# The recurrent stage as one block of 64 steps, with a new order in the gating stage and thirty products that nothing reads

**Profile.** How to read it: one execution, slowest core, us unless ns; L and a number is a source line. 1 busy time by engine, 2 the same in 40 slices (tenths; PEclk the granted TensorE clock), 3 DMA queues, 4 the chain that set the end, 5 groups by cost and what they waited for, 6 DMA issues and landing times. The chain is left out here.

```text
span 2213.5 us, 41489 instructions
## 1 busy us (share of the span) xinstructions
PE 1819.8 (82%) x15824; PEld 1296.9 (59%) x15824; DVE 1530.4 (69%) x3314; ACT 1007.2 (46%) x1964; POOL 770.3 (35%) x491
## 2 busy tenths in 40 slices
PE   2577887778888689974599799999999559999997
PEld 1345556456656568863377487777878434454543
DVE  3678878877876444556411599999998458888863
ACT  1565766766766344421111344444444224544442
POOL 0554754844844200033300466666565100000000
PEclk9868778787577799975555899999999769999999
DMA  2110110110111070000111000000000000000000
GB/s 74 46 46 6 42 47 6 42 46 4 44 55 31 6 199 1 1 1 15 38 40 37 15 7 5 7 6 7 7 4 2 6 10 5 15 10 10 11 5 10
DMA packets 91849, 53.49 MB, mean 24 GB/s; under 512 B 19941, under 2 KB 87045, under 8 KB 91655
## 3 DMA queue, kind: packets, MB, share of 16 engines
q1 hardware_dynamic: 89608, 46.65, 7.7%
q0 software_dynamic: 2048, 4.20, 0.7%
HBM read 25.21 MB, written 25.62 MB: 23 GB/s over the span
## 5 line engine op out<-in xcount | busy, mean ns | idle before, releaser
L2508 ACT ACTIVATE arena<-upper_banks 128x512 f32<-128x512 f32 x128 | 75.9, 593 | 162.3 <-PE upper_banks L2468 160.7
L3019 ACT ACTIVATE arena<-lower_banks,moe_b 128x512 f32<-128x512 f32 x128 | 87.9, 687 | 135.5 <-PE lower_banks L3009 125.9
L465 ACT ACTIVATE arena<-upper_banks 128x512 f32<-128x512 f32 x192 | 107.4, 593 | 78.9 <-PE upper_banks L436 48.4
L578 POOL TENSOR_TENSOR score_mha<-score_mha,row_max_mha 128x1024 f32<-128x1024 f32 x64 | 121.5, 1903 | 51.7 <-DVE row_max_mha L516 51.7
L436 PE MATMUL upper_banks<-ident,score_mha 128*128 128x128 f32 x512 | 108.5, 360 | 27.9 <-ACT score_mha L562 14.0
L2424 POOL TENSOR_TENSOR arena<-arena,fw_g 128x1024 f32<-128x1024 f32 x32 | 103.6, 3236 | 70.4 <-DVE arena L2411 70.4
L3035 PE MATMUL upper_banks<-arena,moe_w 128*128 128x512 f32 x256 | 124.5, 595 | 0.0
L3009 PE MATMUL lower_banks<-c_xT,moe_w 128*128 128x512 f32 x256 | 123.1, 598 | 0.0
L2438 POOL TENSOR_TENSOR arena<-arena 128x1024 f32<-128x1024 f32 x32 | 103.4, 3231 | 51.0 <-DVE arena L2433 51.0
L3028 DVE TENSOR_TENSOR arena<-arena,lower_banks 128x512 f32<-128x512 f32 x128 | 86.7, 683 | 49.5 <-ACT arena L3019 47.8
L436 PEld LDWEIGHTS upper_banks<-ident,score_mha 128*128 128x128 f32 x512 | 78.0, 183 | 66.3 <-issue 33.8
(11 more groups left out here) (488 smaller groups left out, 5158.3 us busy)
## 6 DMA issues: line engine op xcount, KB each, us to landing
routed_rows<-zero_row SPq DMA_DIRECT2D x9, 2048.0 KB, 9.5
ctx_cur<-in_ctx_dram SPq DMA_DIRECT2D x16, 256.0 KB, 2.9
arena<-routed_rows SPq DMA_DIRECT2D x39, 64.0 KB, 1.8
expert_rows<-arena SPq DMA_DIRECT2D x39, 64.0 KB, 1.5
moe_w<-in_L_ffn_W_dram SPq DMA_DIRECT2D x2, 1024.0 KB
out_dram<-arena SPq DMA_DIRECT2D x8, 256.0 KB, 2.3
arena<-in_mask_Bx1x1xS_ff_dram SPq DMA_DIRECT2D x16, 64.0 KB, 2.7
arena<-in_L_ffn_W_dram SPq DMA_DIRECT2D x8, 128.0 KB
```

What stands on the lines that cost most here:

```text
L465: nc.scalar.activation(PT[:, 4 * half:4 * half + 4, :], pair[2][:, 512 * half:512 * half + 512].rearrange("k (p q) -> k p q", p=4), ACT.Copy)\
L578: nc.gpsimd.tensor_tensor(sc, sc, bcast(row_max[stream][:, u % ring[stream], :], 2, SEQ), ALU.subtract)\
L3019: nc.scalar.activation(plan.hid[:, e % plan.ring, c, :], bank(i % 2), ACT.Relu, bias=w["moe1_b1"][:, e, c:c + 1])\
```

**Old kernel.**

- time, median of 3 runs: 2221.81 us
- profiled execution: time: 2215.1 us
- profiled execution: span: 2213.5 us
- TensorE busy: 1819.8 us (82%)
- VectorE busy: 1530.4 us (69%)
- ScalarE busy: 1007.2 us (46%)
- GpSimd busy: 770.3 us (35%)
- mean granted clock of TensorE, share of full speed: 0.841
- matmul of 512 columns, float32, of the last stage (L3035), mean of 256: 595 ns

**Computes.**

```python
def _lstm(inp, w, b):
    def step(carry, xt):
        c, hdd = carry
        g = jnp.concatenate([xt, hdd], axis=-1) @ w + b
        i, j, f, o = jnp.split(g, 4, axis=-1)
        new_c = jax.nn.sigmoid(f) * c + jax.nn.sigmoid(i) * jnp.tanh(j)
        new_h = jax.nn.sigmoid(o) * jnp.tanh(new_c)
        return ((new_c, new_h), new_h)
    _, hs = jax.lax.scan(step, init, inp.transpose(1, 0, 2))
hiddens = _lstm(jnp.concatenate([x, c], axis=-1), lstm_w, lstm_b)
hiddens = jax.nn.relu(hiddens @ ffn_w1 + ffn_b1) @ ffn_w2 + ffn_b2
...
# the experts, on x + hiddens, normalized
logits = (x @ w_red) @ wg_n.T
gates = jax.nn.softmax(logits, axis=1)
scores, idx = jnp.max(gates, axis=1), jnp.argmax(gates, axis=1)
h = gelu(x @ W1[idx] + b1[idx])
o = (h @ W2[idx] + b2[idx]) * scores
```

**Patch.** The 64 steps become one block. The clearing of the state, the first projection and the last four feed-forward slots are in that block, the clearing of two bias tiles moves to GpSimd in it, and SyncE waits for the weights at its end. In the gating stage TensorE turns the hidden states of the next group before the logits of this one, and GpSimd copies one group further ahead. Between the gating and the expert tiles TensorE multiplies thirty times into a bank that nothing reads (`unread_products`).

```diff
-        with ExitStack() as sems:
-            S = Signals(nc, sems)
-            with nc.Block() as block:
-                @block.vector
-                def _(dve):
-                    for tag in ("moe0", "moe1"):
-                        nc.vector.memset(w[tag + "_b2"][:, :], 0.0).then_inc(S["cleared"], 1)
-                    nc.vector.memset(h[:, :], 0.0).then_inc(S["cleared"], 1)
-                    nc.vector.memset(c[:, :], 0.0).then_inc(S["cleared"], 1)
-            finish_phase(nc, S)
-
...
+        def fed_at(k):
+
+            n, slot = k // FEED - 1, k % FEED
+            return n, slot, FEED * n
+
+        with ExitStack() as sems:
+            S = Signals(nc, sems)
             with nc.Block() as block:
                 @block.tensor
                 def _(pe):
                     for slot in range(FEED):
                         project_tensor(slot, 0, 0)
-            finish_phase(nc, S)
-
-        def lstm_steps(S, first, with_loads, is_last):
-
-            feed_at = feeds(not with_loads)
-            with nc.Block() as block:
-                @block.tensor
-                def _(pe):
-                    for k in range(LSTM_UNROLL):
+                    for k in range(SEQ):
                         if k >= 1:
                             pe.wait_ge(S["h"], k)
+                        else:
+                            pe.wait_ge(S["state_cleared"], 2)
                         for j in PE_GATES:
                             nc.tensor.matmul(gate_home(j, k // FEED, k % FEED * BATCH, BATCH), lstm_wh[:, j * C:(j + 1) * C],
                                              h[:, :], start=False, stop=True, skip_group_check=True)\
                                 .then_inc(S["gates"], 1)
-                        if not is_last or k // FEED + 1 < LSTM_UNROLL // FEED:
-                            project_tensor(k % FEED, k // FEED + 1, first + (k // FEED + 1) * FEED)
-                        if k in feed_at:
-                            n, slot, offset = feed_at[k]
-                            if slot == 0 and offset >= 0:
-                                pe.wait_ge(S["h_stored"], offset + FEED)
-                                if with_loads and offset == 0:
+                        if k // FEED + 1 < SEQ // FEED:
+                            project_tensor(k % FEED, k // FEED + 1, (k // FEED + 1) * FEED)
...
+                    pe.wait_ge(S["h_stored"], SEQ)
+                    for slot in range(FEED):
+                        feed_tensor(pe, S, SEQ // FEED - 1, slot, SEQ - FEED)
 
                 @block.vector
                 def _(dve):
...
+                    for slot in range(FEED):
+                        feed_vector(dve, S, SEQ // FEED - 1, slot, SEQ - FEED)
...
                 @block.gpsimd
                 def _(pool):
-                    for k in range(LSTM_UNROLL):
+                    for tag in ("moe0", "moe1"):
+                        nc.gpsimd.memset(w[tag + "_b2"][:, :], 0.0).then_inc(S["b2_cleared"], 1)
+                    for k in range(SEQ):
                         pool.wait_ge(S["h"], k + 1)
-                        nc.gpsimd.tensor_copy(seq_x[:, bass.ds((first + k) * BATCH, BATCH)], h[:, :])\
+                        nc.gpsimd.tensor_copy(seq_x[:, bass.ds(k * BATCH, BATCH)], h[:, :])\
                             .then_inc(S["h_stored"], 1)
-                if with_loads:
-                    @block.sync
-                    def _(sp):
-                        for dst, src in loads[:n_hid0]:
-                            sp.dma_start(dst, src).then_inc(arriving["hid0_loaded"], 16)
-                        for dst, src in loads[n_hid0:]:
-                            sp.dma_start(dst, src).then_inc(arriving["weights_loaded"], 16)
+
+                @block.sync
+                def _(sp):
+                    for dst, src in loads[:n_hid0]:
+                        sp.dma_start(dst, src).then_inc(arriving["hid0_loaded"], 16)
+                    sp.wait_ge(S["b2_cleared"], 2)
+                    for dst, src in loads[n_hid0:]:
+                        sp.dma_start(dst, src).then_inc(arriving["weights_loaded"], 16)
+                    sp.wait_ge(arriving["weights_loaded"], 16 * (len(loads) - n_hid0))
             finish_phase(nc, S)
-
-        with ExitStack() as sems:
-            S = Signals(nc, sems)
-            project_first(S)
-            lstm_steps(S, 0, True, False)
-            for i in range(1, SEQ // LSTM_UNROLL - 1):
-                lstm_steps(S, i * LSTM_UNROLL, False, False)
-            lstm_steps(S, SEQ - LSTM_UNROLL, False, True)
-            feed_last(S)
-        with nc.Block() as block:
-            @block.sync
-            def _(sp):
-                sp.wait_ge(arriving["weights_loaded"], 16 * (len(loads) - n_hid0))
         finish_phase(nc, arriving)
...
+        def unread_products(pe, count):
+            for _ in range(count):
+                nc.tensor.matmul(bank(7)[:, :], w["ident_bf16"][0:PART_ROWS, :],
+                                 w["sel"][:, 0:E // 2, :].rearrange("r e q -> r (e q)"), start=True, stop=True)
+
...
             @block.tensor
             def _(pe):
+                hidden_turn_tensor(pe, 0)
                 for g in range(GROUPS + 1):
-                    hidden_turn_tensor(pe, g)
                     places_tensor(pe, g - 1)
                     unit_turn_tensor(pe, g)
+                    hidden_turn_tensor(pe, g + 1)
                     logits_tensor(pe, g)
                 pe.wait_ge(S["tile_weights"], 1)
+                unread_products(pe, 30)
                 at = {}
                 for j in range(-1, EXPERT_TILES + 2):
                     tile_turn_tensor(pe, j + 1)
@@ -2231,8 +2201,8 @@
             @block.gpsimd
             def _(pool):
                 pool.wait_ge(S["ones_set"], 1)
-                for g in range(-1, GROUPS + 1):
-                    hidden_gpsimd(pool, g + 1)
+                for g in range(-2, GROUPS + 1):
+                    hidden_gpsimd(pool, g + 2)
                     scatter_gpsimd(pool, g - 1)
         finish_phase(nc, S)
```

More of the change, by code:

```diff
@@ L1287, in phase_a @@
         first_stage(S, None, None, GROUPS - 1)
-LSTM_UNROLL = 16
 FEED = 4
@@ L1428, in feed_vector @@
                     .then_inc(S["fed_stored"], 1)
-        def feeds(with_first):
-            out = []
-            for k in range(LSTM_UNROLL):
[L1434 to L1439, removed]
-            with nc.Block() as block:
-                @block.tensor
-                def _(pe):
[L1444 to L1450, removed]
-            finish_phase(nc, S)
-        def project_first(S):
+        def fed_at(k):
[3 more added lines that the diff above has]
+            S = Signals(nc, sems)
             with nc.Block() as block:
@@ L1474, in _ @@
                                 .then_inc(S["gates"], 1)
-                        if not is_last or k // FEED + 1 < LSTM_UNROLL // FEED:
-                            project_tensor(k % FEED, k // FEED + 1, first + (k // FEED + 1) * FEED)
-                        if k in feed_at:
-                            n, slot, offset = feed_at[k]
-                            if slot == 0 and offset >= 0:
-                                pe.wait_ge(S["h_stored"], offset + FEED)
-                                if with_loads and offset == 0:
+                        if k // FEED + 1 < SEQ // FEED:
+                            project_tensor(k % FEED, k // FEED + 1, (k // FEED + 1) * FEED)
+                        if k >= FEED:
+                            n, slot, start = fed_at(k)
+                            if slot == 0:
+                                pe.wait_ge(S["h_stored"], start + FEED)
+                                if n == 0:
                                     pe.wait_ge(arriving["hid0_loaded"], 16 * n_hid0)
-                            feed_tensor(pe, S, n, slot, first + offset)
+                            feed_tensor(pe, S, n, slot, start)
+                    pe.wait_ge(S["h_stored"], SEQ)
+                    for slot in range(FEED):
+                        feed_tensor(pe, S, SEQ // FEED - 1, slot, SEQ - FEED)
                 @block.vector
                 def _(dve):
-                    for k in range(LSTM_UNROLL):
+                    nc.vector.memset(h[:, :], 0.0).then_inc(S["state_cleared"], 1)
+                    nc.vector.memset(c[:, :], 0.0).then_inc(S["state_cleared"], 1)
+                    dve.wait_ge(S["state_cleared"], 2)
+                    for k in range(SEQ):
                         dve.wait_ge(S["sig_keep"], k + 1)
@@ L1503, in _ @@
                             .then_inc(S["h"], 1)
-                        if k in feed_at:
-                            n, slot, offset = feed_at[k]
-                            if with_loads and slot == 0 and offset == 0:
+                        if k >= FEED:
+                            n, slot, start = fed_at(k)
+                            if n == 0 and slot == 0:
                                 dve.wait_ge(arriving["hid0_loaded"], 16 * n_hid0)
```

(33 more changed lines are left out.)

**Outcome.** New time over old: 0.9522, so faster.

The changed kernel takes 2114.49 us (median of 4, 2110.43 to 2118.96) against 2221.38 us (median of 4, 2218.57 to 2221.94) in the same measurement: ratio 0.9522, 95% interval 0.9496 to 0.9548, or 106.9 us fewer.

A forecast was written before the change was run, and what follows sets the result against it. Bounds: the step chain in the recurrent stage, VectorE's wait for turned hidden states in gating, half-clock TensorE in the tiles. 23 + 14 - 4 + 48 = 81 us saved; likeliest 2143 us, range 2130 to 2193 us.

The forecast's parts named there:

- the size of a tile at full clock: Expert tiles: 3.33 us a tile becomes 2.1 us, as waits and queue do not shrink; 39 times 1.23 us, about 48 us.
- That the tiles hold the clock: Expert tiles: once the products raise TensorE to 2.4 GHz, the tiles keep it; chance 6 in 10, without it 33 us saved.
- The recurrent stage: Recurrent steps as one block: nearly all of 16.6 us between blocks goes, plus 4 us at each side; about 23 us.
- The gating stage: Gating: turning hidden states ahead of the logits saves about 2.4 us in six or seven groups; 14 us.
- The delay by the products: Ahead of the expert tiles: thirty products outlast the 10.34 us in which TensorE waits, costing 4 us.
- The forecast way to a slower kernel: Products delay tiles by 8 us without raising the clock, and the long block waits for code: about 2232 us; slower 0.03.

**Why the prediction was right and where it was wrong.**

The change was forecast to make the kernel faster by some 79 us, to 2143 us with a range from 2130 to 2193 us (its terms add up to 81 us, or 2141 us); it took 2114.5 us, 107 us fewer. The direction and the three mechanisms (no halts between blocks, an earlier turn in the gating, a higher clock in the tiles) were right, and the sum was too small.

The main cause of the outcome is the clock of TensorE in the 39 expert tiles. In the profiled executions the time from the last scatter to the first gather behind the tiles fell from 144.2 to 85.6 us, 58.7 of the 97.3 us by which the spans differ. The granted clock there is 1.00 (2.4 GHz) instead of 0.50 (1.2 GHz), with the same instructions. With the thirty unread products alone taken out of the changed kernel the clock was 0.50 again and the kernel took 2177.8 us, 63.3 us more; with them alone put into the kernel before it took 2160 to 2168 us in three of four executions, against 2220.3 us.

The step that failed is the size of a tile at full clock. The prediction said that "waits and the queue of loads and stores do not shrink" and took 2.1 us a tile instead of half of 3.33 us, 48 us in all. Measured are 1.82 us, 39 times 1.55 = 60 us below the 3.37 us of before. The rows are SyncE's queue: the stores of two successive tiles before, and of two after with the load between them.

```profile
1112.93 0.33 SPq L2095 DMA_DIRECT2D expert_rows<-arena  x1
1116.30 0.33 SPq L2095 DMA_DIRECT2D expert_rows<-arena  x1
...
1094.93 0.33 SPq L2063 DMA_DIRECT2D expert_rows<-arena  x1
1096.02 0.34 SPq L2057 DMA_DIRECT2D arena<-routed_rows  x1
1096.75 0.33 SPq L2063 DMA_DIRECT2D expert_rows<-arena  x1
```

The step was wrong on both counts. The queue is not a limit: the load and the store above occupy it for 0.34 and 0.33 us of a tile's 1.82 us. And the waits shrank as well, because they were TensorE's own: its weight loads for the bias product waited 0.33 us each at half clock and 0.17 us at full clock, and two more waits of 0.20 and 0.22 us a tile are gone from the list (waits: us in total, times, longest; the first three lines are of 100 us of tiles before, the last of 56 us of tiles after).

```profile
PEld upper_banks L2161 <- issue: 9.9, 30, 0.3
PEld upper_banks L2163 <- issue: 6.7, 30, 0.2
PEld upper_banks L2142 <- issue: 5.9, 30, 0.2
...
PEld upper_banks L2129 <- issue: 5.2, 31, 0.2
```

The products themselves show no wait in these stretches, before or after, so the 0.43 us a tile that the prediction kept back stood in no row. Halving the tile's whole time would have given 1.67 us and come closer.

That the tiles hold the clock was given 6 chances in 10, since nothing showed it. They held it in all four traces in which they reached it. What the prediction did not see is that they can reach it without help: by their times, 4 of 18 executions of the kernel before did so (their mean granted clock over the whole execution is 0.870 to 0.875; the others on record have 0.831 to 0.848). Over all kernels with fewer than thirty products ahead of or within the tiles, 6 of 34 executions have times of the full clock; with thirty ahead, 7 of 8. These counts mix measurements on at least two chips, and the four executions of before all come from one measurement of seven, in which no kernel with thirty products ahead ran. Within the measurement of the single parts, all on one chip, it is 3 of 4 with the products and 1 of 19 without. The products change the odds rather than open a way that was shut. That all four executions of before in the first measurement were at half clock is in part luck, and it makes the gain larger: against executions of before that came to full clock (2158 to 2165 us) the change would be worth about 50 us.

The recurrent stage was put at 23 us: 16.6 us of halts between blocks and 2 times 4 us at its ends, less a little. With the single block alone the kernel was 23.1 us faster and the stretch 24.3 us shorter: 16.1 us between the steps, 5.1 us ahead of them and 3.1 us behind. In the profiled execution of the changed kernel the stretch gained 20.4 us, because the attention work at its head ended 3 us later there: TensorE ran it at half clock, 32 products (L453) in 1.90 us where they took 1.11 us before.

The gating stage was put at 14 us and gave 20.1 us with the new order alone (its three executions with the times of half clock). The step was 2.4 us for "six or seven groups"; from the first scatter to the last it is 16.1 us, and the first scatter itself follows the first copy 2.7 us earlier, which the sum left out.

The delay by the products was put at 4 us. From the last scatter's end to the first tile it was 1090.1 - 1085.8 = 4.3 us and became 1052.9 - 1045.9 = 7.0 us: 2.7 us.

By the traces all this makes 97 us, 16 us more than the sum of 81 us: 14.7 us from the tiles with the products ahead of them (58.7 us where 48 - 4 = 44 us were forecast), 5.2 us from the gating (19.2 us in these traces), less 2.6 us from the recurrent stage and 1.0 us elsewhere. The medians differ by 107 us. The other 10 us are not attributed: executions of the changed kernel lie at 2110.4 and 2111.1 us and at 2117.9 and 2119.0 us, the profiled one was of the latter, and the profiled one of before, at 2215.1 us, was below its median.

The forecast way to a slower kernel, a long block that waits for its own code, did not come: the steps of the single block take 170.8 us where 63 times 2.70 us are 170.1 us. Its 2232 us do not follow from its terms either: 8 us of delay, no gain from the block and the 14 us of the gating make about 2216 us.

**What to carry to other kernels.**

Where TensorE shows as fully busy, look at the granted clock before anything else: a stage can be busy from end to end at half the rate, and then the number of its instructions per microsecond is what tells. A wait ahead of such a stage can be filled with products that nobody reads, if they last until the clock has risen; eight did not, thirty did, and the price was 2.7 us. A stage that holds either clock makes a kernel's time jump from execution to execution, so a change has to be judged by executions with the same clock, and one trace is not enough to know which was caught.

**What the runs showed of the hardware.**

The tile loop has two lasting speeds with the same instructions: 67 matmuls in 20 us at a granted clock of 0.50 for some 130 us on end, with TensorE shown as busy all the time, and 123 or 124 matmuls in 20 us at 1.00 until the last tiles. Without products ahead of the tiles the clock rose within the first tiles in some executions and not in others. In both traces that show it (the new gating order alone, and the thirty products moved into the tiles) it rose at the same place, behind the turn of the fourth tile: the next product takes 0.69 us there and 1.22 us in the traces that stay at half clock, and in none of these does the clock rise later. Up to that place one trace that rose and one that did not agree within 0.05 us from turn to turn (first four turns at 0, 0.90, 2.85 and 4.35 us, and at 0, 0.95, 2.90 and 4.39 us without any products); what decides, the traces do not show.

VectorE's conversion of the slots takes 1.48 us in three groups of the changed gating stage, those with a copy of GpSimd beside it, and took 0.17 us before, where no copy ran at that point. In one group it starts at 1017.68 us and ends at 1019.16 us, and the copy beside it ends at 1019.12 us. In the kernel before it was another operation of VectorE (L1960) that lay beside the copy: 0.72 us, to 1047.59 us with the copy's end at 1047.53 us, and 0.19 us in the changed kernel, where no copy runs at its time. By these rows the operation beside the copy ends with it. That the copy holds it up is inferred: the conversion starts 0.38 us ahead of the copy's row and would, at 0.17 us, have been done before it. The delay costs little here. The scatters stand behind the same copy on GpSimd and start 0.32 us after it, so no more than these 0.32 us of a group's 6.18 us can be due to the conversion.
